# State-space loop: weight rows halved before they are turned, turned by transfers, and a third projection bank

### Which function is being tuned?

```python
proj = jnp.einsum('bsd,ed->bse', x, in_proj_w)        # e = 8192 gate + 10240 conv + 128 dt
gate = proj[..., :INTER]
hBC = proj[..., INTER:INTER + CONV_DIM]
dt = proj[..., INTER + CONV_DIM:]
xc = conv over time, 4 taps per channel, of hBC, plus conv_b
hBC = jax.nn.silu(xc)                                 # hs (128 heads x 64), B and C (8 groups x 128)
dt = jnp.clip(jax.nn.softplus(dt + dt_bias), 0.0, 100.0)
xch = hs * dt[..., None]
A_cum = jnp.cumsum(dt * -exp(A_log), axis=-1)         # within chunks of 128 tokens
L = jnp.exp(_segsum(A_dt))                            # exp of differences of A_cum, lower triangle
Y_diag = einsum(C, B, L, xch); Y_off = einsum(C, state of the chunk before, exp(A_cum))
y = Y_diag + Y_off + hs * D
g = y * jax.nn.silu(gate)
gg = g * rsqrt(mean of g * g in each of 8 groups + EPS)
return jnp.einsum('bsi,oi->bso', gg * norm_w, out_proj_w)
```

### What does the change do?

Two weight tiles (hs and gate rows of a pair, or B and C rows of a group) are now one unit. ScalarE writes the unit's high parts and VectorE its low parts straight from the f32 rows as they landed, into one f16 buffer of 128 x 2048; one transfer within SBUF then turns all 16 blocks into the unit's weight buffer (two for pairs, one for B and C). TensorE no longer turns input weights, in this stage or for the first units in the stage ahead of it, and the bank that this took becomes a third projection bank: hs rows take the first and second, gate rows the third and the first. Running sums are loaded in two halves of 512 KB two pairs ahead, and VectorE subtracts the first half ahead of the taps and the second where both were. The squares of the gated output are written over y instead of into a tile of their own, the f32 rows and the out-projection rows have one buffer each, and the last group is unrolled in all queues.

The diff, cut to its core; TensorE's, ScalarE's, VectorE's and GpSimd's parts follow those of the transfers, in this order:

```diff
-        m.raw = [sb(f"in_raw{k}", [P, 2, D]) for k in range(2)]
-        m.raw_first = sb("in_raw_first", [P, 2, D])
-        m.w_p = [[sb(f"w_in_{p}{a}", [P, DC, P], F16) for p in "hl"] for a in range(2)]
+        m.raw = sb("in_raw", [P, 2, D])
+        m.nat = sb("in_parts", [P, 2, 2, D], F16)
+        m.w_pair = [sb(f"w_pair{k}", [P, 4 * DC, P], F16) for k in range(2)]
+        m.w_bc = sb("w_bc", [P, 4 * DC, P], F16)
...
-def load_pair_rows(m, sp, dst, landed, a, b):
-
-    sp.dma_start(dst[:, 0:1, :], m.w_in[:, ds(a, 1), :]).then_inc(landed, 16)
-    sp.dma_start(dst[:, 1:2, :], m.w_in[:, ds(b, 1), :]).then_inc(landed, 16)
+def load_unit(m, sp, a, b):
+
+    sp.dma_start(m.raw[:, 0:1, :], m.w_in[:, ds(a, 1), :]).then_inc(m.raw_landed, 16)
+    sp.dma_start(m.raw[:, 1:2, :], m.w_in[:, ds(b, 1), :]).then_inc(m.raw_landed, 16)
+
+
+def turn_unit(m, sp, to):
+
+    sp.dma_start(to[:, :, :], m.nat[:, :, :, :].rearrange("p a s d -> p (a s d)"), transpose=True
+                 ).then_inc(m.w_landed, 16)
+
+
+def high_unit(nc, m, act, count):
+
+    act.wait_ge(m.raw_landed, count * 32)
+    act.wait_ge(m.w_landed, count * 16)
+    nc.scalar.activation(m.nat[:, :, 0, :], m.raw[:, :, :], ACT.Copy, scale=WS).then_inc(m.nat_hi, 1)
+
+
+def low_unit(nc, m, dve, count):
+
+    dve.wait_ge(m.nat_hi, count + 1)
+    nc.vector.scalar_tensor_tensor(m.nat[:, :, 1, :], m.raw[:, :, :], WS, m.nat[:, :, 0, :], ALU.mult, ALU.subtract
+                                   ).then_inc(m.nat_lo, 1)
 
 
...
-    sq = sb("sq", [P, HALF])
-    bank_free = [sem(f"proj_bank_free{h}") for h in range(2)]
+    bank_free = [sem(f"proj_bank_free{b}") for b in range(3)]
...
-    b_proj, b_w, b_t, b_l, b_y, b_x, b_o = (m.bank[0:2], *m.bank[2:8])
+    b_first, b_second, b_third, b_t, b_l, b_y, b_x, b_o = m.bank
+    b_proj = ((b_first, b_second), (b_third, b_first))
...
+    def freed(u, z, h):
+
+
+        return (bank_free[(0, 1, 2, 0)[2 * z + h]], (u * 2 + 1, u + 1, u + 1, u * 2 + 2)[2 * z + h] + CREDIT)
+
+    def is_last(g, j):
+        return isinstance(j, int) and j == GP - 1 and not isinstance(g, int)
 
...
+            def load_sums(n, k, h):
+                if not isinstance(n, int) or n >= 2:
+                    sp.wait_ge(g_done, n * 4 + (2 * h - 6 + CREDIT))
+                    alone(sp, m.held)
+                cols = slice(h * HALF, (h + 1) * HALF)
+                sp.dma_start(acum_k[k][:, :, cols], acum_rows[ds(n, 1), :, cols].rearrange("a e t -> (a e) t")
+                             .partition_broadcast(P)).then_inc(acum_landed[k][h], 16)
+
...
+            def turn_next(g, j):
+                sp.wait_ge(m.nat_lo, g * 9 + j + 5)
+                alone(sp, m.held)
+                sp.wait_ge(half_ready, g * 36 + j * 4 + 8 + CREDIT)
+                alone(sp, m.held)
+                turn_unit(m, sp, (*(w_pair[q % 2] for q in range(GP - 2)), w_bc, *w_pair)[j])
+
+            def load_next(g, j):
+                sp.wait_ge(m.nat_lo, g * 9 + j + 6)
+                alone(sp, m.held)
+                if j == 4:
+                    load_unit(m, sp, g + (B_T + 1), g + (C_T + 1))
+                else:
+                    n = g * GP + (j + 4 if j < 4 else j + 3)
+                    load_unit(m, sp, n + HS_T, n + GATE_T)
+
...
-            def turn(src, a, tile):
-
-                pe.wait_ge(w_lo, tile + CREDIT)
-                for c_ in range(DC):
-                    last = nc.tensor.transpose(b_w[:, c_ * P:(c_ + 1) * P], src[:, a, c_ * P:(c_ + 1) * P],
-                                               m.ident[:, :])
-                last.then_inc(w_turned, 1)
-
-            def multiply(a, tile, h):
-                pe.wait_ge(w_lo, tile + 1 + CREDIT)
-                pe.wait_ge(bank_free[h], tile + CREDIT)
+            def multiply(w, z, u, h):
+                pe.wait_ge(m.w_landed, u * 16 + 32)
+                free, count = freed(u, z, h)
+                pe.wait_ge(free, count - 1)
                 cols = slice(h * HALF, (h + 1) * HALF)
                 passes = [ab for c_ in range(DC) for ab in split_passes(
-                    w_p[a][0][:, c_, :], w_p[a][1][:, c_, :], m.xh[:, c_, cols], m.xl[:, c_, cols])]
-                for i, (x, w) in enumerate(passes):
-                    last = nc.tensor.matmul(b_proj[h][:, :], x, w, start=i == 0, stop=i == len(passes) - 1)
+                    w[:, 2 * DC * z + c_, :], w[:, 2 * DC * z + DC + c_, :], m.xh[:, c_, cols], m.xl[:, c_, cols])]
+                for i, (x, w_) in enumerate(passes):
+                    last = nc.tensor.matmul(b_proj[z][h][:, :], x, w_, start=i == 0, stop=i == len(passes) - 1)
                 last.then_inc(half_ready, 1)
 
...
-            def step(g, j, k, first, ahead, beyond):
-                n, tile = g * GP + j, g * 18 + j * 2 + 4
-                src = raw_first if is_last(j) else raw[k]
+            def step(g, j, k, first, left):
+                n, u = g * GP + j, g * 9 + j + 2
+                w = w_bc if is_last(g, j) else w_pair[1 - k]
                 turn_hs(g, j, k, 0, first)
                 turn_hs(g, j, k, 1, first)
                 if not first:
                     outputs(n - 1, 1 - k, 1)
-                if ahead:
-                    multiply(0, tile, 0)
-                    multiply(0, tile, 1)
-                if beyond:
-                    if is_last(j):
-                        pe.wait_ge(first_landed, g * 32 + 64)
-                    else:
-                        pe.wait_ge(in_landed[k], g * 128 + (j + 2 - k) * 16 + 32)
-                    turn(src, 0, tile + 2)
+                if left:
+                    multiply(w, 0, u, 0)
+                    multiply(w, 0, u, 1)
                 turn_out(g, j, k)
                 if first:
                     pe.wait_ge(out_added, g * TT + CREDIT)
                 outputs(n, k, 0)
-                if ahead:
-                    multiply(1, tile + 1, 0)
+                if left:
+                    multiply(w, 1, u, 0)
                 if first:
                     pe.wait_ge(off_taken, g + 1 + CREDIT)
                 from_state(n, k)
-                if ahead:
-                    multiply(1, tile + 1, 1)
-                if beyond:
-                    turn(src, 1, tile + 3)
+                if left:
+                    multiply(w, 1, u, 1)
 
...
-            def cut(a, tile):
-
-                act.wait_ge(w_turned, tile + 2)
-                act.wait_ge(half_ready, tile * 2 - 2 + CREDIT)
-                nc.scalar.activation(w_p[a][0][:, :, :].rearrange("p c e -> p (c e)"), b_w[:, :], ACT.Copy,
-                                     scale=WS).then_inc(w_hi, 1)
-
...
                     for h in range(2):
                         silu_pair(g, j + 1, 1 - k, h)
+                    if left >= 3:
+                        high_unit(nc, m, act, g * 9 + j + 5)
                     for h in range(2):
                         silu_gate(g, j + 1, 1 - k, h)
-                    if beyond:
-                        cut(1, tile + 3)
                     decays(n + 1, 1 - k)
...
-            def differences(n, k):
-
-                dve.wait_ge(acum_landed[k], (n - k) * 8 + 16)
+            def differences(n, k, h):
+
+                dve.wait_ge(acum_landed[k][h], (n - k) * 8 + 16)
                 dve.wait_ge(slots_ready, n + 1)
-                for h in range(2):
-                    a = acum_k[k][:, :, h * HALF:(h + 1) * HALF].rearrange("p e (t l) -> p e t l", l=P)
-                    at_s = steps_k[k][:, AC_ + 8 * h:AC_ + 8 * h + 8].rearrange("p (t e) -> p e t", e=2)
-                    nc.vector.tensor_tensor(a, a, at_s.unsqueeze(3).to_broadcast([P, 2, 4, P]), ALU.subtract
-                                            ).then_inc(diff_done, 2)
+                a = acum_k[k][:, :, h * HALF:(h + 1) * HALF].rearrange("p e (t l) -> p e t l", l=P)
+                at_s = steps_k[k][:, AC_ + 8 * h:AC_ + 8 * h + 8].rearrange("p (t e) -> p e t", e=2)
+                nc.vector.tensor_tensor(a, a, at_s.unsqueeze(3).to_broadcast([P, 2, 4, P]), ALU.subtract
+                                        ).then_inc(diff_done, 2)
 
...
-            def step(g, j, k, first, ahead, beyond):
-                n, tile = g * GP + j, g * 18 + j * 2 + 4
-                bc = is_last(j)
+            def step(g, j, k, first, left):
+                n, u = g * GP + j, g * 9 + j + 2
+                bc = is_last(g, j)
                 cv, t0 = g * 10 + j + 3, (g + 1 + PAIRS if bc else n + 1)
                 times_dt(n, k, 0)
                 times_dt(n, k, 1)
                 if not first:
                     skip(n - 1, 1 - k, 1)
                     add_off(n - 1, 1)
-                if ahead:
-                    add_taps(cv, t0, 0)
-                    add_taps(cv, t0, 1)
-                if beyond:
-                    cut(0, tile + 2)
+                if left:
+                    if not bc:
+                        differences(n + 1, 1 - k, 0)
+                    add_taps(u, 0, cv, t0, 0)
```

(165 more changed lines are left out.)

172 lines of the change are left out of this document (60 added, 112 removed).

### Where does the old version spend its time?

One profiled execution on the slowest core, in us unless ns is written; L12 is line 12 of the kernel. 1 busy time (PEld: TensorE's weight loads), 2 busy tenths in 40 slices (PEclk: granted clock), 3 DMA queues, 4 the chain that ended last, 5 costly groups with the idle time before them and its releaser, 6 DMA issues. The chain is left out here.

```text
span 2754.5 us, 51371 instructions
## 1 busy us (share of the span) xinstructions
PE 2509.9 (91%) x15620; PEld 1319.8 (48%) x15620; DVE 1762.4 (64%) x2416; ACT 1420.3 (52%) x2086; POOL 986.5 (36%) x886
## 2 busy tenths in 40 slices
PE   6799999999999977999999999999999999999967
PEld 3344444444444333554554554554554554555543
DVE  4355555555555466786785885885876875876844
ACT  3355555555555514763673663763763764664731
POOL 1000000000000011681781781871871862853841
PEclk8899999999999988999999999999999999999978
DMA  4543333443333310431231231330330330321301
GB/s 128 147 94 94 90 90 90 95 96 93 94 90 91 82 50 27 137 122 40 96 118 39 96 122 36 122 119 16 122 119 13 122 126 31 126 97 35 115 20 46
DMA packets 168570, 240.26 MB, mean 87 GB/s; under 512 B 27762, under 2 KB 96002, under 8 KB 160274
## 3 DMA queue, kind: packets, MB, share of 16 engines
q1 hardware_dynamic: 168466, 238.74, 30.0%
HBM read 174.70 MB, written 12.85 MB: 68 GB/s over the span
## 5 line engine op out<-in xcount | busy, mean ns | idle before, releaser
L854 ACT ACTIVATE probs<-bank 128x512 f32<-128x512 f32 x512 | 304.9, 597 | 411.8 <-PE bank L779 407.2
L1422 PE MATMUL bank<-xT_hi,w_in_h 128*128 128x512 f16 x1152 | 438.6, 381 | 52.7 <-DVE conv L1767 51.2
L1767 DVE SCALAR_TENSOR_TENSOR conv<-bank,chan,conv 128x510 f32<-128x510 f32 (+2 forms) x480 | 351.8, 745 | 192.7 <-ACT conv L1600 164.1
L1422 PE MATMUL bank<-xT_lo,w_in_h 128*128 128x512 f16 x1152 | 438.0, 380 | 9.8 <-issue 9.8
L1422 PE MATMUL bank<-xT_hi,w_in_l 128*128 128x512 f16 x1152 | 438.0, 380 | 0.0
L898 DVE TENSOR_REDUCE neg_max<-bank 128x2 f32<-128x512 f32 x512 | 324.4, 684 | 95.7 <-PE bank L760 95.4
L1964 POOL TENSOR_TENSOR g_t<-acum_slot,cb_diag 128x512 f32<-128x512 f32 x256 | 320.4, 1273 | 92.9 <-ACT acum_slot L1626 70.3
L725 POOL COPY vals_slot<-vals 128x80 f32 (+1 forms) x64 | 16.2, 254 | 850.2 <-PE bank L790 850.2
L1975 POOL TENSOR_TENSOR gated<-y,gate 128x512 f32 (+1 forms) x128 | 198.0, 1547 | 76.5 <-DVE y L1812 76.5
L890 DVE SCALAR_TENSOR_TENSOR q_l<-bank,q_h 128x512 f16<-128x512 f32 x128 | 87.8, 686 | 200.9 <-ACT q_h L833 200.9
L1581 PE MATMUL bank<-wout_h,gated_h 128*128 128x512 f16 x512 | 195.1, 381 | 21.2 <-DVE gated_l L1937 21.2
(11 more groups left out here) (225 smaller groups left out, 4438.4 us busy)
## 6 DMA issues: line engine op xcount, KB each, us to landing
acum_slot<-acum_rows SPq DMA_DIRECT2D x64, 1024.0 KB, 4.8
in_raw<-_L_attn_b_in_proj_w_dram SPq DMA_DIRECT2D x128, 256.0 KB, 4.6
rope_raw<-in_L_attn_a_Wq_rope_dram SPq DMA_DIRECT2D x64, 256.0 KB, 2.9
q_b<-q_h SPq DMA_DIRECT2D x128, 128.0 KB, 2.3
q_a<-q_h SPq DMA_DIRECT2D x128, 128.0 KB, 2.3
q_a<-q_l SPq DMA_DIRECT2D x128, 128.0 KB, 2.4
out_raw<-L_attn_b_out_proj_w_dram SPq DMA_DIRECT2D x64, 256.0 KB, 5.0
grow_slot<-grow_rows SPq DMA_DIRECT2D x128, 128.0 KB, 5.1
```

The lines of the kernel that those rows point to most:

```text
L854: nc.scalar.activation(probs[u][:, :, :].rearrange("p e q -> p (e q)"), st_bank[u % 2][:, :], ACT.Exp, scale=EXP_SCALE).then_inc(exp_done, 1)
L1422: last = nc.tensor.matmul(b_proj[h][:, :], x, w, start=i == 0, stop=i == len(passes) - 1)
L1767: nc.vector.scalar_tensor_tensor(acc[:, :, back:], src[:, :, 0:256 - back], chan[:, ds(t0, 1), 3 - back], acc[:, :, back:], ALU.mult, ALU. ...
```

### What were the times without the change?

| | before |
|---|---|
| median of three runs | 2752.31 us (2750.45 to 2754.55) |
| the profiled execution, own time | 2756.22 us |
| its span in the trace | 2754.5 us |
| granted TensorE clock, mean | 0.974 |
| TensorE matmul busy | 2509.9 us (91%) |
| VectorE busy | 1762.4 us (64%) |
| ScalarE busy | 1420.3 us (52%) |
| GpSimd busy | 986.5 us (36%) |
| from 1300 to 2680 us: TensorE, VectorE, ScalarE, GpSimd busy | 1265.46, 1004.89, 774.61, 813.09 us of 1380 us |

### What was predicted before the run?

GpSimd was taken to bound the step at about 15.9 us (TensorE about 15.5): 1.2 us on 64 steps is 77 us, plus some 13 us at group boundaries, 90 us together; predicted 2662 us, range 2615 to 2745.

### Did it help?

New time over old: 0.994, so faster.

| | after | before |
|---|---|---|
| median of four runs | 2737.99 us (2736.34 to 2739.11) | 2753.38 us (2750.45 to 2754.55) |
| ratio to before | 0.994 (95%: 0.9927 to 0.9952) | |
| span of the profiled execution | 2735.9 us | 2754.5 us |
| granted TensorE clock, mean | 0.962 | 0.974 |
| GpSimd busy | 1076.2 us | 986.5 us |

The kernel is 15 us faster, where 90 were forecast. A group gained 2.4 us, of which six middle steps gave 0.4; the gain lies almost wholly at the group boundaries. Most of it is in one step: the first of a group, in which GpSimd clears its sums, went from 18.4 to 18.7 us between slot copies to 16.2 in six of the eight groups.

A forecast was written before the change was run, and what follows sets the result against it.

The forecast's parts named there:

- GpSimd's wait for the exponentials goes: GpSimd in each loop step: its 1.21 us wait goes, as the exponentials can start about 1.7 us earlier.
- GpSimd loses no work and so allows a step of 15.9 us: GpSimd in the loop: work stays, only the 1.21 us wait leaves its 17.09 us step, giving about 15.9 us.
- the 77 us set down for 64 steps: Loop steps: 1.2 us gained on each of 64 steps, 77 us together.
- VectorE's halving is about even: VectorE's low parts in the loop: one wider operation replaces two, at about even cost.
- the differences only have to move earlier: VectorE in each step: one of two difference operations (3.43 us) runs before the taps, so exponentials start about 1.7 us earlier.
- TensorE's 0.86 us of weight turns a step: TensorE in each step: two weight turns of 0.43 us each are taken off it, 0.86 us.
- its 0.7 us of waiting for the bank: TensorE before the projections: a third bank removes most of the wait for VectorE's taps, about 0.7 us a step.
- the group boundaries give 13 us: Group boundaries, with four weight turns each: a gain of some 13 us over the kernel.
- turning transfers stay under 10 us: Turning transfers of 512 KB: under 10 us each, judged from 128 KB within SBUF in 2.3 us.
- the rival that they take 20: Turning transfers cost 20 us: a step takes 22.6 us, the kernel about 3100 us; slower was given 0.19.
- The time that may pass before ScalarE is held: ScalarE must not overwrite parts until read: some 14 us of a step may pass before it is held.

### Why was the prediction wrong?

The forecast was 2662 us, faster by 90 us; measured were 2738 us, faster by 15: inside the range of 2615 to 2745 us, but with a sixth of the gain. The main cause: after the change GpSimd sets the step, almost without a gap, and two kinds of VectorE operation that read both inputs from SBUF, the new low parts and the differences, make it wait. GpSimd's operations of one step add up to 14.7 us before and 16.4 us after, by its timelines. With one input of those VectorE operations taken from a PSUM bank, in the same order and over as many columns (the low parts in two operations of half the width), the kernel took 2630 us.

- **That GpSimd's wait for the exponentials goes, because half of the differences now runs ahead of the taps.** The wait of 1.21 us in every step is down to 0.2 or nothing, but the reason given is not shown: with both halves behind the taps again it was only 0.35 us, since GpSimd itself comes late.
- **That GpSimd loses no work and so allows a step of 15.9 us.** This is the step that failed. The forecast took the 17.09 us of GpSimd's step, struck out the wait, and held its busy time fixed. But busy time holds waiting for SBUF: the pair of weighings went from 2.50 to 3.50 us once a difference ran beside it, the gating from 1.87 to 2.25, and the squares stayed at 1.72 where they take 1.04 alone. The waits that vanished, 1.9 us a step (1.21 for the exponentials and 0.69 for the outputs y that VectorE adds up), came back as 1.7 us of longer operations. Steps stayed at 17.01 us against 17.08, so of the 77 us set down for 64 steps about 5 came.
- **That VectorE's halving is about even, one wide operation for two.** Mis-sized, and the wrong thing was counted. The old low part read a weight tile from a PSUM bank and took 0.68 us twice; the new one reads rows and high parts both from SBUF and takes 2.13 us on the average, 1.22 us where GpSimd is idle. With the low parts written by two operations that read a bank in place of the rows, the kernel took 2685 us: 53 of the missing 76 us hang on where this one operand lies.
- **That the differences only have to move earlier.** Setting both halves behind the taps and the output sum again gave 2739 us, the same. The weighings fell to 2.67 us and the sum of squares rose from 1.27 to 2.13 us: here, with GpSimd almost without slack, the order did not lower the price, it only chose which operation pays.
- **That TensorE's 0.86 us of weight turns a step and its 0.7 us of waiting for the bank count.** The turns did not, in a middle step: with three of the four blocks of each weight turn left out of the kernel before, a step kept 17.09 us and the kernel took 2739 us. By the timelines a step before was a circle of exponentials, first taps, taps and differences on ScalarE and VectorE; TensorE's waits (45.2 us for the taps, 39.1 for GpSimd) fit an engine that stands beside that circle, not on it. After the change the first wait was 19.5 us and the second 94.7. The wait for the bank was not taken out by itself.
- **That the group boundaries give 13 us.** Right in kind and size: a group is 2.4 us shorter, 2.0 of it outside the middle steps, times 8 is 16 us, which is about the whole gain. In six of the eight groups the first step fell from at least 18.4 us to 16.2, and with three quarters of the loop's turns left out of the kernel before to 16.3, so there TensorE's turns were on the path.
- **That turning transfers stay under 10 us, against the rival that they take 20.** Right: 5.0 us, and the rival did not come. Plain copies of the same bytes, landing after 3.6 us, gave 2735 us. The time that may pass before ScalarE is held was put at some 14 us; in the step read it was 8.3 us, from the transfer's issue at 1726.01 to the next high parts at 1734.35, and 5.0 still fits.

The Trainium skill, "SBUF — State Buffer", section "Who interferes with whom", says that a VectorE instruction with two SBUF inputs contends with a GpSimd instruction that reads SBUF, and one with at most one SBUF input, outside the two-port modes, does not. The traces agree: beside GpSimd's work the 1024-wide difference takes up to 2.3 us with both inputs in SBUF and 1.2 us with one in a bank. By that rule the new operation could have been told from the old one in the diff.

Not tried: the third bank by itself, and, in the kernel before, the early differences by themselves or the differences with one input from a bank. How much each would be worth once the conflicts are out is open.

### What carries over to other kernels?

When a change moves an operand of VectorE from PSUM to SBUF, look at what GpSimd runs beside it: busy time of either engine may hold waiting for the other, so a floor taken from busy rows is not fixed. Read the length that an operation has alone from a stretch in which the other engine is idle, and compare. And before counting time taken off the busiest engine, find the circle that sets the step, by following who waits for whom once round; an engine that is busy for most of a step can still stand beside it.

### What did the runs show of the hardware?

- Where a VectorE operation with two inputs in SBUF met GpSimd's, the profile counted the waiting as busy time. A difference that began after a pair of weighings (at 1744.50 and 1744.33) took 2.17 us in place of 1.22, and the pair 3.47 in place of 2.51: each lost about 1 us. One that began just ahead of such a pair (at 1727.35 and 1727.44) kept 1.22 us, and the pair took 3.50: GpSimd alone paid.
- Even a copy of 40 columns on GpSimd took 0.41 us in place of 0.22 where it ran beside VectorE's 256-wide sum of two SBUF tiles, which took 0.65 us in place of 0.42.
- A transfer within SBUF that turns 512 KB of f16 held the issuing queue for 2.6 and 3.1 us in the two steps read and landed after 5.0 us; a plain copy of the same bytes held it for 0.5 us and landed after 3.6 us.
